# Second layer: gated outputs turned by DMA from high and low parts in SBUF in place of TensorE transposes; gate projection behind the state products

### What does this kernel compute?

```python
def _L1_attn_ref(hidden_states, Wq, Wk, Wv, Wg, Ws, Wo, g_norm_weight):
    H, DK, DV, M = (16, 64, 128, 64)
    ...
    q = to_heads(hidden_states @ Wq, DK)
    k = to_heads(hidden_states @ Wk, DK)
    v = to_heads(hidden_states @ Wv, DV)
    s = jnp.clip(to_heads(hidden_states @ Ws, M), CLAMP_MIN, CLAMP_MAX)
    o = jnp.transpose(_chunk_abc(q, k, v, s), (0, 2, 1, 3))   # linear attention: key states, softmax, value states
    g = (hidden_states @ Wg).reshape(b, t, H, DV)
    o = o * jax.lax.rsqrt(jnp.mean(jnp.square(o), axis=-1, keepdims=True) + EPS) * g_norm_weight
    o = o * (g * jax.nn.sigmoid(g))
    return o.reshape(b, t, VALUE_DIM) @ Wo
```

### What does the change do?

The transposes of `og` on TensorE go away. ScalarE rounds `og` itself, in SBUF, to an f16 tile `og_hi`, VectorE writes the remainder to `og_lo`, and SyncE turns each with one transposing DMA (128 x 1024 f16, 256 KB) into `ot_hi` and `ot_lo`. The output projection waits for these transfers. In the pairs that had a `turn_o` and are not the last of a batch, the gate projection `nxt[2]` moves from before the state products to behind them, and the first value projection `nxt[3]` from before `turn_ok` to behind it. The first outputs of a pair wait for `og` to be written instead of for `ot_lo`. The loads of the last feed-forward weights stand between the transfers of the last batch in SyncE's order.

```diff
+        at[0] = (at[0] + 7) // 8 * 8
+        og_hi, og_lo = (view(NCH * DV).bitcast(f16) for _ in range(2))
...
+            def turn_outputs(it):
+                b, p = divmod(it, PAIRS)
+                if p == 0 and b:
+                    sp.wait_ge(wo_done, b)
+                if it < 2:
+                    sp.wait_ge(wo_split, it + 1)
+                for src, ready, dst, loaded in ((og_hi, og_hi_ready, ot_hi, ot_hi_loaded), (og_lo, og_lo_ready, ot_lo, ot_lo_loaded)):
+                    sp.wait_ge(ready, it + 1)
+                    sp.dma_start(dst[:, 2 * p:2 * p + 2, :].rearrange("p h (c t) -> p (h c) t", t=TOK), src,
+                                 transpose=True).then_inc(loaded, 16)
...
+                for p in range(PAIRS):
+                    turn_outputs((b - 1) * PAIRS + p)
...
-            def act_keep_o(it, p, split=2):
-
-                act.wait_ge(og_turned, it + 1)
-                act.wait_ge(wo_split, split)
-                nc.scalar.copy(ot_hi[:, bass.ds(p * 2, 2), :], ps[:, 6:8, :]).then_inc(ot_hi_ready, 1)
+            def act_keep_o(it):
+
+                act.wait_ge(og_ready, primed(it + 1))
+                act.wait_ge(ot_hi_loaded, primed(16 * it))
+                nc.scalar.copy(og_hi.rearrange("p (h c d) -> p h c d", h=2, c=NCH),
+                               og.rearrange("p c h d -> p h c d")).then_inc(og_hi_ready, 1)
...
-            def keep_o_low(it, p):
-
-                dve.wait_ge(ot_hi_ready, it + 1)
-                nc.vector.tensor_tensor(ot_lo[:, bass.ds(p * 2, 2), :], ps[:, 6:8, :],
-                                        ot_hi[:, bass.ds(p * 2, 2), :], ALU.subtract).then_inc(ot_ready, 1)
+            def keep_o_low(it):
+
+                dve.wait_ge(og_hi_ready, it + 1)
+                dve.wait_ge(ot_lo_loaded, primed(16 * it))
+                nc.vector.tensor_tensor(og_lo.rearrange("p (h c d) -> p h c d", h=2, c=NCH), og.rearrange("p c h d -> p h c d"),
+                                        og_hi.rearrange("p (h c d) -> p h c d", h=2, c=NCH),
+                                        ALU.subtract).then_inc(og_lo_ready, 1)
...
-            def turn_o(it):
-
-                pe.wait_ge(og_ready, primed(it + 1))
-                for h in range(2):
-                    for c in range(NCH):
-                        last = nc.tensor.transpose(ps[:, 6 + h, c * TOK:(c + 1) * TOK], og[:, c, h, :], ident[:, :])
-                last.then_inc(og_turned, 1)
+            def outputs_loaded(count):
+                pe.wait_ge(ot_hi_loaded, primed(16 * count))
+                pe.wait_ge(ot_lo_loaded, primed(16 * count))
...
             def o_before(it, j):
-                pe.wait_ge(ot_ready, primed(it))
+                pe.wait_ge(og_ready, primed(it))
...
-                    nxt[2]()
+                    if not before:
+                        nxt[2]()
                     chunk_states(it, j)
                     ok_within(it, j)
                     ok_before(it, j)
-                if next_b is None:
-                    nxt[3]()
+                    nxt[2 if before else 3]()
 
                 turn_ok(it, j)
-                if next_b is not None:
+                if before:
                     nxt[3]()
                 nxt[4]()
-                if before:
-                    turn_o(it - 1)
                 nxt[5]()
                 turn_pv(it, j)
...
             def output_projection(it):
 
-                pe.wait_ge(ot_ready, primed(it))
+                outputs_loaded(it)
                 pe.wait_ge(wo_split, 2)
-                heads(0, H1 - 4)
-                turn_o(it)
-                heads(H1 - 4, H1 - 2)
-                pe.wait_ge(ot_ready, primed(it + 1))
+                heads(0, H1 - 2)
+                outputs_loaded(it + 1)
                 heads(H1 - 2, H1).then_inc(wo_done, 1)
```

More of the change, by code:

```diff
@@ L203, in build_program @@
             pv_ready pv_turned pc_ready b_done b_masked o_done ssq1_ready total2_ready var1_ready
-            gain_ready og_ready og_turned ot_hi_ready ot_ready wo_done
+            gain_ready og_ready og_hi_ready og_lo_ready ot_hi_loaded ot_lo_loaded wo_done
             wu_loaded wu_mixed wd_loaded w2_loaded scales_ready wu_done wu_high_ready wu_scaled wd_done wd_copied wd_stage dn_hi_ready x4_staged x4_turned
@@ L221, in build_program @@
          pv_turned, pc_ready, b_done, b_masked, o_done, ssq1_ready, total2_ready, var1_ready, gain_ready,
-         og_ready, og_turned, ot_hi_ready, ot_ready, wo_done, wu_loaded, wu_mixed, wd_loaded, w2_loaded, scales_ready, wu_done, wu_high_ready,
+         og_ready, og_hi_ready, og_lo_ready, ot_hi_loaded, ot_lo_loaded, wo_done, wu_loaded, wu_mixed, wd_loaded, w2_loaded, scales_ready, wu_done, wu_high_ready,
          wu_scaled, wd_done, wd_copied, wd_stage, dn_hi_ready, x4_staged, x4_turned, xt4_ready, xt4_lo_ready,
@@ L232, in build_program @@
                   cinv_ready, pc_ready, total2_ready, var1_ready, k4t_copied, q4t_copied,
-                  res_ready, b_masked, ot_ready, og_ready)
+                  res_ready, b_masked, og_ready, ot_hi_loaded, ot_lo_loaded)
         def primed(count):
@@ L353, in _ @@
             last = (BATCH - 1) * PAIRS
+            turn_outputs(last)
+            turn_outputs(last + 1)
             sp.wait_ge(vg_done, (last + 3) * NCH)
@@ L357, in _ @@
                 sp.dma_start(dst, src).then_inc(w2_loaded, 16)
+            for p in range(2, PAIRS - 2):
+                turn_outputs(last + p)
             sp.wait_ge(vg_done, (last + 7) * NCH)
             sp.dma_start(wd_raw, a["w_down"]).then_inc(wd_loaded, 16)
+            for p in range(PAIRS - 2, PAIRS):
+                turn_outputs(last + p)
             for b in range(BATCH - 1):
@@ L625, in act_pair @@
                 if before:
-                    act_keep_o(it - 1, p - 1, 2 - j)
+                    act_keep_o(it - 1)
                 if nxt:
@@ L648, in act_batch @@
                     act_squares1(it + (PAIRS - 1), range(NCH))
-                    act_keep_o(it + (PAIRS - 1), PAIRS - 1)
+                    act_keep_o(it + (PAIRS - 1))
             def act_up_high(i):
@@ L666, in act_last_pair @@
                 act_up_high(3)
-                act_keep_o(it - 1, PAIRS - 2)
+                act_keep_o(it - 1)
                 act_up_high(4)
@@ L672, in act_last_pair @@
                 act_up_high(7)
+                act_keep_o(it)
                 for n in range(4):
@@ L676, in act_last_pair @@
                                    ps[:, n % 2, :]).then_inc(wd_copied, 1)
-                act_keep_o(it, PAIRS - 1)
             first = act_project_steps(0, 0)
@@ L1127, in dve_pair @@
                 if before:
-                    keep_o_low(it - 1, p - 1)
+                    keep_o_low(it - 1)
                 if nxt:
@@ L1161, in dve_batch @@
                         late()
-                    keep_o_low(it + (PAIRS - 1), PAIRS - 1)
+                    keep_o_low(it + (PAIRS - 1))
                     residual1(b)
@@ L1201, in dve_last_pair @@
                 nc.vector.tensor_tensor(pc, ps[:, 2, :], cinv, ALU.mult).then_inc(pc_ready, 1)
-                keep_o_low(it - 1, PAIRS - 2)
+                keep_o_low(it - 1)
                 up_low(4)
@@ L1310, in _ @@
             steps = down_weight_steps()
+            keep_o_low(BATCH * PAIRS - 1)
             steps[0]()
-            keep_o_low(BATCH * PAIRS - 1, PAIRS - 1)
             steps[1]()
@@ L1820, in pe_last_pair @@
                 turn_down(3)
-                heads(8, 10)
-                turn_o(it)
-                heads(10, 12)
+                heads(8, 12)
                 pe.wait_ge(wd_copied, 4)
```

### What does the profiler show before the change?

How to read it: one execution, slowest core, us unless ns; L and a number is a source line. 1 busy time by engine, 2 the same in 40 slices (tenths; PEclk the granted TensorE clock), 3 DMA queues, 4 the chain that set the end, 5 groups by cost and what they waited for, 6 DMA issues and landing times.

```text
span 1150.9 us, 23686 instructions
## 1 busy us (share of the span) xinstructions
PE 1079.2 (94%) x8747; PEld 688.1 (60%) x8760; DVE 855.7 (74%) x1764; ACT 614.9 (53%) x1872; POOL 103.9 (9%) x67
## 2 busy tenths in 40 slices
PE   6778988996999999999999999999999999999998
PEld 4512233344567677776766867676866666666665
DVE  5866577787888888688888378888478888485446
ACT  4887887875555554255555255555245555433332
POOL 2100000000230101101010001000000102200001
PEclk8899999998999999999999999999999999999999
DMA  5120002010200000000000000000002000000001
GB/s 204 78 73 33 33 1 83 1 65 1 92 2 0 0 0 2 19 2 1 0 0 19 2 1 1 0 0 19 1 1 80 0 7 30 1 19 2 35 36 37
DMA packets 7841, 28.24 MB, mean 25 GB/s; under 512 B 1632, under 2 KB 2656, under 8 KB 6880
## 3 DMA queue, kind: packets, MB, share of 16 engines
q1 hardware_dynamic: 7776, 27.35, 6.5%
HBM read 21.05 MB, written 2.10 MB: 20 GB/s over the span
## 4 chain that ended last, share of the span: by engine, by line
PE 68%; DVE 18%; ACT 6%; issue 5%; DMA 1%; POOL 0%; DVEq 0%; POOLq 0%; ACTq 0%
PE ps L1489 11%; PE ps L1474 10%; PE ps L1755 7%; PE ps L1886 6%; PE ps L1706 5%; PE ps L1897 3%; PE ps L1689 3%; PE ps L1617 2%; DVE region_b_sb L1078 2%; ACT region_b_sb L599 2%; PE ps L1605 2%; PE ps L1664 2%; PE ps L1700 2%; PE ps L1384 2%; PE ps L1426 1%
## 5 line engine op out<-in xcount | busy, mean ns | idle before, releaser
L1489 PE MATMUL ps<-region_a_sb 128*128 (+1 forms) x768 | 186.0, 379 | 1.4 <-ACT region_b_sb L557 1.4
L482 ACT ACTIVATE region_b_sb<-ps 128x1024 f32<-128x1024 f32 x128 | 123.2, 1026 | 28.0 <-PE ps L1374 27.9
L1474 PE MATMUL ps<-region_a_sb 128*128 128x512 f16 x564 | 128.0, 379 | 4.4 <-issue 2.8
L563 ACT ACTIVATE region_b_sb<-ps 128x256 f32<-128x256 f32 x128 | 52.0, 406 | 127.2 <-PE ps L1489 127.2
L1489 PEld LDWEIGHTS ps<-region_a_sb 128*128 128x128 f16 x768 | 72.3, 98 | 71.0 <-issue 4.8
L1034 DVE RECIPROCAL region_b_sb<-region_b_sb 128x512 f32<-128x512 f32 x32 | 107.3, 3353 | 1.1
L398 POOL TENSOR_TENSOR region_b_sb<-region_b_sb,half_sb 128x8 f32<-128x8 f32 x32 | 52.4, 1637 | 549.2 <-DVE region_b_sb L1039 549.2
L1474 PEld LDWEIGHTS ps<-region_a_sb 128*128 (+1 forms) x564 | 54.6, 98 | 64.5 <-issue 4.0
L588 ACT ACTIVATE region_a_sb<-ps 128x128 f32<-128x128 f32 x256 | 66.9, 284 | 43.1 <-PE ps L1706 43.1
L599 ACT ACTIVATE region_b_sb<-ps,region_b_sb 128x64 f32<-128x64 f32 x256 | 77.8, 335 | 16.6 <-DVE region_b_sb L1116 14.5
L1755 PE MATMUL ps<-w_out_sb,region_b_sb 128*128 128x256 f16 x768 | 85.8, 273 | 0.0
(11 more groups left out here) (191 smaller groups left out, 2034.3 us busy)
## 6 DMA issues: line engine op xcount, KB each, us to landing
w_out_sb<-in_w_all SPq DMA_DIRECT2D x16, 448.0 KB, 4.0
xs_sb<-x_sb SPq DMA_DIRECT2D x8, 512.0 KB, 3.2
region_b_sb<-in_w_ff SPq DMA_DIRECT2D x3, 1024.0 KB, 4.8
region_b_sb<-in_x_t SPq DMA_DIRECT2D x4, 512.0 KB, 3.8
x_sb<-in_x SPq DMA_DIRECT2D x1, 2048.0 KB, 7.8
region_b_sb<-in_w_out SPq DMA_DIRECT2D x1, 2048.0 KB, 8.9
region_a_sb<-in_w_ug SPq DMA_DIRECT2D x1, 2048.0 KB, 8.1
out_x<-x_sb SPq DMA_DIRECT2D x3, 512.0 KB, 2.6
```

Of the source, the lines that this page charges most:

```text
L482: nc.scalar.activation(probs[:, s % 4], ps[:, 2 * (s % 2):2 * (s % 2) + 2, :], ACT.Exp).then_inc(exp_done, 1)
L1474: last = nc.tensor.matmul(ps[:, bank, :], columns_of(w, k, p, n * 128, 128), xp[:, k, :], start=(i == 0), stop=(i == len(products) - 1))
L1489: last = nc.tensor.matmul(ps[:, c % 2, :], xp[:, k, c * TOK:(c + 1) * TOK], columns_of(w, k, p, QKS, VG), start=(i == 0), stop=(i == len(p ...
```

### How fast was the old version?

| | before |
|---|---|
| median of 3 runs | 1155.28 us (1154.6 to 1157.38) |
| the profiled execution: its own time, its span | 1152.73 us, 1150.9 us |
| TensorE matmul busy | 1079.2 us (94%) |
| VectorE busy | 855.7 us (74%) |
| ScalarE busy | 614.9 us (53%) |
| DMA queue of the transfers, share of 16 engines | 6.5% |
| chain that ended last, by engine | PE 68%, DVE 18%, ACT 6%, issue 5%, DMA 1% |

### What was expected?

The prediction took TensorE, hardly ever idle in the steady loop, as the bound, with ScalarE's softmax next. Its sum was 1155.3 - 4 (batch ends) - 1 (last pair) + 2 (first batch's transfer) = 1152 us, likely 1138 to 1174.

### Did it help?

The edit cost 0.59% of the run time.

The changed kernel takes 1161.56 us (median of 6 runs, 1158.67 to 1163.47) against 1154.8 us of the kernel before on the same chip: ratio 1.0059, 95% interval 1.0043 to 1.0074. It is slower by about 7 us.

A forecast was written before the change was run, and what follows sets the result against it.

The forecast's parts named there:

- 33 us of removed TensorE work: Second layer, 32 head pairs: the change takes away eight transposes, 1.04 us, per pair, 33 us in all.
- the steady pairs: Second layer's steady loop: little gain expected from removing the transposes; sum for 24 steady pairs about 0.
- The step that failed: Steady pair: ScalarE's copy of first values ends about 0.45 us later, uses up its 0.51 us wait; softmax times unchanged.
- The batch ends: Four batch ends, where transposes lie between output heads with nothing to wait for: 4 x 1.0 = 4 us gained.
- The first batch's transfer: First batch: the low part is made late, after the late norms, and its transfer costs about 2 us.
- The last pair: Last head pair: removing the transposes gives perhaps 1 us.
- The transfers: Turned 256 KB transfers, unpriced in the trace, set beside a plain 512 KB copy landing in 3.2 us.
- The way to 1180 us: Each turned transfer takes about 8 us, one after the other; every batch end stalls 7 us. Slower: chance 0.29.

### Why was the prediction wrong?

**Outcome and main cause.** 1152 us was forecast, with faster the likeliest; 1161.56 us was measured, slower by 0.6%, inside the range given (1138 to 1174). The main cause is a new wait for ScalarE's exponential of the gates. The change moved the gate projection directly ahead of the turn of the normalised key products, and the first value projection, which writes the same PSUM bank, directly behind it, so that projection must wait until the exponential has read the bank: 8.6 us in 27 pairs, where the kernel before waited 0.8 us. The reordering put alone into the kernel before, transposes kept, took 1163.04 us against 1154.4 us, 8.6 us more. The changed kernel with the value projections' two banks swapped, which takes this wait away, took 1151.65 us against 1154.4 us. That this is close to the forecast of 1152 us is luck: its pairs are 0.15 us shorter than before, where no gain was forecast, and its first batch's end is 3.2 us longer.

**Where the 33 us of removed TensorE work went.** That the steady pairs would get nothing from it was right. With the old order put back and the transposes gone, a steady pair takes 19.50 us, exactly as before. Where 1.04 us of transposes stood, TensorE waits for the softmax: 20.7 us of such waits between 300 and 1030 us, 2.8 before. From the turn of the normalised key products to the projection behind the turn of the probabilities it takes 4.60 us with the transposes and 4.60 us without. TensorE was busy 94% of the time in the kernel before, but at that place there was nothing to gain: its last weight load already waited 0.28 us for the softmax, so ScalarE set the time there with the transposes in place.

**The step that failed.** The prediction said that the first value projection would end about 0.45 us later, use up the 0.51 us for which ScalarE waits ahead of its softmax, and leave start and end of the softmax as they were. It followed the order of the instructions and the copy, and left out that the projection's bank had first to be read. Measured, the first value projection started 0.94 us after the turn of the key products, of which 0.43 us are the turn itself, which the prediction had counted, and the rest is that wait; ScalarE's 0.51 us were used up and more, and the softmax started 2.99 us after the turn. The forecast amounts to the 1.36 us of before plus the 1.3 us of one projection, by which the turn comes earlier, so about 2.65 us; some 0.34 us are missing. That is the loss per steady pair, 19.84 against 19.50 us, 24 times: 8.2 us. This term of the sum had been put at about 0.

**The batch ends.** The heads were counted 4 us shorter; they got 0.88 us shorter each (22.00 to 21.12 us), 3.5 us in all. Not all of it reached the end: in the second batch the heads started after 0.4 us of idle time, because the low part's transfer, issued at 632.73 us, took 4.29 us to land, at 637.02, and the heads began at 637.1. The first batch's transfer, counted at 2 us, held TensorE 2.21 us.

**The last pair** was to give 1 us and gave nothing (18.83 against 18.84 us): TensorE waits there for GpSimd's mixing of the last weights, 2.7 us. In the kernel before, the same stretch held the transposes, 0.6 us of waiting for VectorE ahead of them, and 1.1 us of that wait. The transposes had filled a wait. With the terms as measured the sum is 8.2 - 3.5 + 0.4 + 0 + 2.2 = 7.3 us, against 6.8 us of difference between the medians.

**The transfers.** That a transfer would land about as fast as a plain copy of 512 KB held for the median: 256 KB turned landed in 3.2 us (median of 64, the slowest 4.9). The way to 1180 us, transfers of 8 us each that hold every batch end, did not come about: beside the 0.4 us of the second batch only the first batch waited, because its low part was ready 8.9 us after the high part's transfer had begun.

### What carries over to other kernels?

Work taken off the busiest engine is worth only the distance to the next engine's chain at that place. Look there for a wait that exists already: here TensorE was 94% busy, yet a weight load already waited 0.28 us for the softmax, and the distance was nothing. When an instruction is moved, follow not only who reads its result but also who must be done with the PSUM bank that the next instruction writes; here a swap of two banks turned a 0.6% loss into a 0.3% gain. Whether the place of the transposes could be filled with work that feeds nothing on the waiting chain was not tried.

### What did the runs show of the hardware?

A transposing DMA of 256 KB from SBUF to SBUF landed in 3.2 us, as long as a plain copy of 512 KB (3.2 to 3.5 us), and the two transfers of a pair occupied SyncE's issue for 2.62 us, about 1.3 us each, where a plain copy took 0.53 us. The 64 transfers added 67,584 packets. The Trainium skill, in "Advanced Engine Details and Errata", section "X-Bar Transpose (TRN2)", says that on TRN2 turned transfers are as fast as regular ones. This case does not agree: while one turned transfer moved alone the profile shows about 190 to 235 GB/s, while one plain copy from SBUF to SBUF moved alone about 330 to 490 GB/s, so about half the rate; the measurement decides.

A wait of TensorE could cost more than its own length. At the end of the first batch four of the kernels waited 2.2 to 2.3 us for the transfer. In two of them the granted clock stayed at 1.00 after it, and 24 matmuls of the last heads took 2.78 us; in the other two (old order put back, banks swapped) the mean granted clock of 6 us right behind the wait was 0.76 and 0.72 of 2.4 GHz, so part of them ran at 1.2 GHz, and the same 24 matmuls took 4.45 and 4.19 us. Here are the two stretches behind the wait with the old order put back (us, busy time and count of TensorE, its weight loads, VectorE, ScalarE, GpSimd, then granted clock, DMA share, GB/s):

```profile
476.00:482.00 6.00, 6.00 (x33) 3.81 (x32) 2.09 (x4) 0.60 (x1) 0.00 (x0) 0.76 0.01 3
482.00:488.00 6.00, 5.94 (x70) 4.18 (x69) 2.83 (x15) 2.06 (x4) 1.01 (x1) 1.00 0.01 3
```

That is 1.7 us of the 3.2 us that the first batch's end cost that kernel, by its profiled execution.

The same happened in the last pair, behind its 2.7 us wait for GpSimd. In three of the four kernels (old order put back, banks swapped, softmax ahead of the values' copy) the mean granted clock of the 6 us around the end of that wait was 0.72, and the pair took 19.45, 19.71 and 19.54 us; in the changed kernel the clock stayed at 1.00 and the pair took 18.83 us. The two matmuls right behind the wait took 2.05 us with the old order put back, 1.10 us in the changed kernel. So the clock fell behind five of these eight waits. Executions of one kernel differ as well: with the banks swapped, three of ten took 1147.6 to 1147.7 us at a mean granted clock of 0.988, the other seven 1150.4 to 1153.8 us at 0.979 to 0.982. Why the clock fell behind some of the waits and not behind others was not settled.
